# Routed expert tiles: the projections of one tile ahead of the output of the one before, and 128-row tiles in the gated stage

### What does this kernel compute?

```python
# block 0: "gated" experts, plus one shared expert for all tokens
routed = xf[tok_idx] * scores_sorted[:, None]           # 4096 rows, sorted by expert
for e in range(8):
    m = (expert_ids == e)[:, None]
    h = silu(routed @ w1[e].T) * (routed @ w3[e].T)     # three 256 x 256 matrices
    out_r = out_r + where(m, h @ w2[e].T, 0)
out = (silu(xf @ sw1.T) * (xf @ sw3.T) @ sw2.T).at[tok_idx].add(out_r * scores_sorted[:, None])

# block 1: "plain" experts
for e in range(8):
    m = (se == e)[:, None]
    h = h + where(m, gelu(xd @ w_in[e] + b_in[e]), 0)   # two 256 x 256 matrices, two biases
    y = y + where(m, h @ w_out[e] + b_out[e], 0)
```

### What was edited?

- `TILE`, `TB` and `ROUTED_TILES` become arguments: the gated stage is called with tiles of 128 rows, of which there are 4096 / 128 + 7 = 39; the plain stage keeps 23 tiles of 256. The slot groups `NH` of the gated router go from 46 to 39.
- Weight buffers: five (gated) and four (plain) for the routed tiles instead of two; the shared expert keeps its own.
- `hT` and `sg` become double. PE's order becomes: transposes of `i + 2`, projections of `i + 1`, output of `i`. ACT and DVE follow the same order.
- With 128-row tiles each tile has one gather, one store of 128 KB, and two transposes; there are eight `xin` buffers of half the size.

```diff
-TILE = 256
-TB = TILE // P
-ROUTED_TILES = K * T // TILE + E - 1
+tiles_of = lambda rows: K * T // rows + E - 1
...
-        self.NH = NH = E * CAP // P if kind == "softmax2" else ROUTED_TILES * TB
+        self.tile, self.NT = tile, tiles_of(tile)
+        self.NH = NH = E * CAP // P if kind == "softmax2" else self.NT * tile // P
...
+    TILE, TB, N = tile, tile // P, tiles_of(tile)
-    N = ROUTED_TILES
-    NX = 4
+    NX = 8 // TB
+    NW = 5 if gated else 4
...
-        sg, hT = sb("sg", [P, DC, TILE]), sb("hT", [P, DC, TILE])
+        sg, hT = ([sb(f"{n}{p}", [P, DC, S]) for p in range(2)] for n in ("sg", "hT"))
...
                 for i in range(N):
-                    p = i % 2
+                    p = i % NW
...
-                    if i >= 2:
-                        sp.wait_ge(u_ready if gated else h_ready, i - 1)
+                    if i >= NW:
+                        sp.wait_ge(u_ready if gated else h_ready, i - NW + 1)
                     sp.dma_start(wbuf[p][:, 0:W2], matrices[:, 0:W2]).then_inc(w_in[p], 16)
-                    if i >= 2:
-                        sp.wait_ge(o_ready, i - 1)
+                    if i >= NW:
+                        sp.wait_ge(o_ready, i - NW + 1)
                     sp.dma_start(wbuf[p][:, W2:WCOLS], matrices[:, W2:WCOLS]).then_inc(w2_in[p], 16)
...
-                turn_tile(0)
-                for i in range(N):
+                def gate_up(i):
                     p = i % 2
                     pe.wait_ge(xT_ready, i + 1)
-                    pe.wait_ge(w_in[p], 16 * (i // 2 + 1))
+                    pe.wait_ge(w_in[i % NW], 16 * (i // NW + 1))
...
                     for c in range(DC):
-                        last = project(pe, p_g[p][:, c, :], w1[p], xT[p], c * P)
+                        last = project(pe, p_g[p][:, c, 0:TILE], w1[i % NW], xT[p], c * P)
...
-                    if i + 1 < N:
-                        turn_tile(i + 1)
+
+                def rows_out(i):
+                    p = i % 2
                     pe.wait_ge(h_ready, i + 1)
-                    pe.wait_ge(w2_in[p], 16 * W2_DMAS * (i // 2 + 1))
+                    pe.wait_ge(w2_in[i % NW], 16 * W2_DMAS * (i // NW + 1))
...
                     for t in range(TB):
-                        last = project_rows(pe, p_o[p][:, t, :], hT, w2[p], t)
+                        last = project_rows(pe, p_o[p][:, t, :], hT[p], w2[i % NW], t)
                     last.then_inc(o_ready, 1)
+                turn_tile(0)
+                turn_tile(1)
+                gate_up(0)
+                for i in range(N):
+                    if i + 2 < N:
+                        turn_tile(i + 2)
+                    if i + 1 < N:
+                        gate_up(i + 1)
+                    rows_out(i)
...
-                copy_turned(0)
-                for i in range(N):
+                def hidden(i):
                     p = i % 2
                     a.wait_ge(g_ready, i + 1)
                     if gated:
-                        if i >= 1:
-                            a.wait_ge(h_ready, i)
-                        a.activation(sg[:], p_g[p], ACT.Silu).then_inc(sg_ready, 1)
+                        if i >= 2:
+                            a.wait_ge(h_ready, i - 1)
+                        a.activation(sg[p][:, :, 0:TILE], p_g[p][:, :, 0:TILE], ACT.Silu).then_inc(sg_ready, 1)
...
+                copy_turned(0)
+                copy_turned(1)
+                hidden(0)
+                for i in range(N):
+                    if i + 2 < N:
+                        copy_turned(i + 2)
                     if i + 1 < N:
-                        copy_turned(i + 1)
+                        hidden(i + 1)
                     if i >= 1:
                         store(i - 1)
...
+                def product(i):
+                    p = i % 2
+                    v.wait_ge(sg_ready, i + 1)
+                    v.wait_ge(u_ready, i + 1)
+                    if i >= 2:
+                        v.wait_ge(o_ready, i - 1)
+                    elif i == 0:
+                        v.wait_ge(o_s, B)
+                    v.tensor_tensor(hT[p][:, :, 0:TILE], sg[p][:, :, 0:TILE], p_u[p][:, :, 0:TILE], ALU.mult).then_inc(h_ready, 1)
...
-                    scale(0)
-                    scale(1)
+                    for i in range(3):
+                        scale(i)
+                    product(0)
                 for i in range(N):
...
+                        if i + 3 < N:
+                            scale(i + 3)
+                        if i + 1 < N:
+                            product(i + 1)
                     v.wait_ge(o_ready, i + 1)
```

More of the change, by code:

```diff
@@ L500, in routing_state, with __init__ @@
     sh.weight = sb("weight", [P, KT])
-    sh.tile_expert = sb("tile_expert", [1, ROUTED_TILES], I32)
+    sh.tile_expert = sb("tile_expert", [1, tiles_of(P)], I32)
 class Router:
     LO_CHUNKS = 4
-    def __init__(self, nc, ctx, sh, signals, name, kind, gate, bias, attn, rows, banks, keep):
+    def __init__(self, nc, ctx, sh, signals, name, kind, gate, bias, attn, rows, banks, keep, tile=2 * P):
         sb = lambda n, shape, dt=F32: ctx.enter_context(nc.sbuf_tensor(f"{name}_{n}", shape, dt))
@@ L775, in vector_place @@
         else:
-            v.tensor_scalar(tiles[:], self.p_tot, TILE / 2 - 0.5, 1.0 / TILE, ALU.add, ALU.mult)
+            v.tensor_scalar(tiles[:], self.p_tot, self.tile / 2 - 0.5, 1.0 / self.tile, ALU.add, ALU.mult)
             v.drain()
@@ L832, in vector_source, with tiled_experts @@
         v.drain().then_inc(self.source_ready, 1)
-def tiled_experts(nc, sh, name, gate, kind, attn, rows, obuf, wts, bias=None, b_out=None):
+def tiled_experts(nc, sh, name, gate, kind, attn, rows, obuf, wts, tile, bias=None, b_out=None):
+    TILE, TB, N = tile, tile // P, tiles_of(tile)
     gated = kind == "sigmoid"
-    N = ROUTED_TILES
-    NX = 4
+    NX = 8 // TB
+    NW = 5 if gated else 4
     WCOLS = wts.shape[2]
@@ L843, in tiled_experts @@
         sem = lambda n: signals(f"{name}_{n}")
-        wbuf = [sb(f"w{p}", [P, WCOLS]) for p in range(2 + gated)]
+        wbuf = [sb(f"w{p}", [P, WCOLS]) for p in range(NW + gated)]
         w1 = [w[:, 0:DC * D].rearrange("p (c n) -> p c n", c=DC) for w in wbuf]
@@ L847, in tiled_experts @@
         w2 = [w[:, W2:WCOLS].rearrange("p (c n) -> p c n", c=DC) for w in wbuf]
-        SHARED, SHARED_AT = 2, (0, 1, 2, 3, 6)
-        bo = [sb(f"bo{p}", [P, D]) for p in range(2)] if not gated else None
+        SHARED, SHARED_AT = NW, (0, 1, 2, 3, 6)
+        bo = [sb(f"bo{p}", [P, D]) for p in range(NW)] if not gated else None
         xin = [sb(f"xin{p}", [P, TB, D]) for p in range(NX)]
         xT = [sb(f"xT{p}", [P, DC, TILE]) for p in range(2)]
-        sg, hT = sb("sg", [P, DC, TILE]), sb("hT", [P, DC, TILE])
+        sg, hT = ([sb(f"{n}{p}", [P, DC, S]) for p in range(2)] for n in ("sg", "hT"))
         y = [sb(f"y{p}", [P, TB, D]) for p in range(2)]
@@ L863, in router_banks @@
                     bank[7][:, 0:NV * NH].rearrange("p (a n) -> p a n", a=NV))
-        router = Router(nc, ctx, sh, signals, name + "r", kind, gate, bias, attn, rows, router_banks, gated)
+        router = Router(nc, ctx, sh, signals, name + "r", kind, gate, bias, attn, rows, router_banks, gated, tile)
         x_in = [sem(f"x_in{p}") for p in range(NX)]
-        w_in, w2_in = ([sem(f"{n}{p}") for p in range(2)] for n in ("w_in", "w2_in"))
+        w_in, w2_in = ([sem(f"{n}{p}") for p in range(NW)] for n in ("w_in", "w2_in"))
         stored = [sem(f"stored{p}") for p in range(2)]
@@ L1012, in _ @@
                             a.wait_ge(h_s, b)
-                        a.activation(sg[:], p_g[0], ACT.Silu).then_inc(sg_s, 1)
+                        a.activation(sg[0][:], p_g[0], ACT.Silu).then_inc(sg_s, 1)
                         if b >= 1:
```

63 lines of the change are left out of this document (29 added, 34 removed).

### What did one profiled run look like?

The page is one execution under the profiler, slowest core; times in us unless marked ns, Lnnn a source line. Parts: engine busy times, 40 slices in busy tenths (PEclk is TensorE's granted clock), DMA queues, the critical chain, the costliest instruction groups (busy, mean ns, idle before and its releaser), DMA issues. The chain is left out here.

```text
span 1997.0 us, 28016 instructions
## 1 busy us (share of the span) xinstructions
PE 1593.1 (80%) x9314; PEld 1247.0 (62%) x9316; DVE 1119.0 (56%) x3119; ACT 740.0 (37%) x2060; POOL 390.2 (20%) x508
## 2 busy tenths in 40 slices
PE   2888978999699787748859898499999867888375
PEld 1777847777588455437648687277878655555232
DVE  4777746232476677641136654533333277888686
ACT  0222321111111699512213243134232136899243
POOL 3000012431531000123264000221000081010000
PEclk8999988999899899969969899699999989999688
DMA  4000021566110000138711000423222140000001
GB/s 126 1 0 0 0 89 47 156 208 187 53 32 11 1 2 2 57 91 253 210 56 33 1 1 15 159 74 114 88 73 69 33 133 9 1 2 2 0 0 42
DMA packets 72351, 121.45 MB, mean 61 GB/s; under 512 B 16800, under 2 KB 46624, under 8 KB 70176
## 3 DMA queue, kind: packets, MB, share of 16 engines
q1 hardware_dynamic: 39296, 64.25, 10.6%
q0 software_dynamic: 11712, 32.00, 5.8%
q10 hardware_dynamic: 21216, 23.60, 3.3%
HBM read 94.12 MB, written 25.69 MB: 60 GB/s over the span
## 5 line engine op out<-in xcount | busy, mean ns | idle before, releaser
L2674 PE MATMUL x_bank<-x_xT,x_wf 128*128 128x320 f32 x512 | 140.7, 436 | 1.4 <-ACT x_xT L2696 1.4
L2685 PE MATMUL x_bank<-x_wp,x_hT 128*128 128x256 f32 x640 | 140.3, 380 | 1.1 <-DVE x_hT L2737 1.1
L123 PE MATMUL x_bank<-x_w,x_hT 128*128 128x256 f32 x432 | 109.8, 397 | 30.7 <-ACT x_hT L1041 11.3
L2685 PEld LDWEIGHTS x_bank<-x_wp,x_hT 128*128 128x128 f32 x640 | 121.0, 190 | 19.0 <-DVE x_hT L2737 3.0
L2038 ACT ACTIVATE a_pr<-a_pr,a_negmax 128x256 f32<-128x256 f32 x256 | 127.1, 502 | 8.4 <-POOL a_negmax L1883 5.1
L115 PE MATMUL x_bank<-x_xT,x_w 128*128 128x256 f32 x552 | 128.7, 383 | 1.4 <-ACT x_xT L1022 1.4
L2674 PEld LDWEIGHTS x_bank<-x_xT,x_wf 128*128 128x128 f32 x512 | 98.1, 192 | 42.0 <-ACT x_xT L2696 1.8
L2711 ACT ACTIVATE x_r<-x_bank 128x320 f32<-128x320 f32 x128 | 55.9, 437 | 174.2 <-PE x_bank L2674 174.2
L115 PEld LDWEIGHTS x_bank<-x_xT,x_w 128*128 128x128 f32 x552 | 105.7, 192 | 16.9 <-ACT x_xT L1022 2.0
L2737 DVE TENSOR_TENSOR x_hT<-x_r 128x320 f32<-128x320 f32 x128 | 63.0, 492 | 94.7 <-ACT x_r L2711 94.7
L2450 ACT ACTIVATE a_pr<-a_pr,a_negmax 128x128 f32<-128x128 f32 (+1 forms) x256 | 113.4, 449 | 5.5 <-DVEq L2543 2.3
(11 more groups left out here) (598 smaller groups left out, 3609.9 us busy)
## 6 DMA issues: line engine op xcount, KB each, us to landing
x_w<-L_ffn_experts SPq DMA_DIRECT2D x23, 512.0 KB, 4.1
x_w<-L_ffn_experts SPq DMA_DIRECT2D x46, 256.0 KB, 3.4
slot_results<-x_y ACTq DMA_DIRECT2D x46, 256.0 KB, 4.5
x_wf<-L_ffn_c_fc SPq DMA_DIRECT2D x8, 1024.0 KB, 6.2
x_wp<-L_ffn_c_proj SPq DMA_DIRECT2D x8, 1024.0 KB, 4.8
x_w<-L_ffn_experts SPq DMA_DIRECT2D x23, 257.0 KB, 4.0
slot_results<-x_y ACTq DMA_DIRECT2D x8, 640.0 KB, 6.3
x_bo<-L_ffn_b_out SPq DMA_DIRECT2D x23, 128.0 KB, 3.4
```

The costliest lines, as they stand in the source:

```text
L123: last = pe.matmul(out, xT[:, c, t * P:(t + 1) * P], w[:, c, :], start=(c == 0), stop=(c == chunks - 1))
L2674: last = pe.matmul(p_g[n % GB], wf[p][:, c, f * P:(f + 1) * P], xT[p][:, c, half * HALF:(half + 1) * HALF], start=(c == 0), stop=(c == DC ...
L2685: last = pe.matmul(p_o[t % 2], hT[:, f, t * P:(t + 1) * P], wp[p][:, f, :], start=(f == 0), stop=(f == FC - 1))
```

### How long did it take before?

| | |
|---|---|
| median of 3 runs | 2000.69 us (1993.92 to 2001.75) |
| profiled execution, its own time | 1998.74 us |
| its span, first to last instruction | 1997.0 us |
| mean granted TensorE clock | 0.924 |
| PE busy | 1593.1 us (80%) |
| weight loads busy | 1247.0 us (62%) |
| DVE busy | 1119.0 us (56%) |
| ACT busy | 740.0 us (37%) |
| POOL busy | 390.2 us (20%) |
| moved by DMA | 121.45 MB, mean 61 GB/s |

### What did the forecast say?

PE was taken to bind, with DMA second. Terms -17.9 + 1.8 - 25.5 - 2.0 - 1.6 = -45.2 us took the profiled 1998.7 to 1953.5, stated as 1954.5 us since the median lies above that execution; range 1943 to 1980.

### What happened to the run time?

Faster: a run takes 2.3% less time than it did.

The changed kernel takes **1951.66 us** (median of 4 runs, 1950.65 to 1954.66) against 2000.26 us for the kernel before (1993.92 to 2001.75): a ratio of 0.9765, 95% interval 0.9742 to 0.9789. 1954.5 was predicted. The profiled execution took 1950.83 us, with a span of 1948.8.

What follows compares the result with a forecast made beforehand.

Steps and rivals of the forecast that it cites:

- case A: Whole kernel: the forecast as reckoned, 1954.5 us, with its own range 1947 to 1966; chance 0.63.
- The wait for `hT` goes: Both stages: a set of projections (1.7 to 3.5 us) covers about 1.1 us of ACT and DVE work.
- Plain tiles: Plain stage: a tile falls from 4.65 to PE's own 3.87 us, -17.9 us over 23 tiles.
- Start of the plain stage: Plain stage: the first projection stands behind tile 1's transposes, 888.2 in place of 886.43, costing +1.8 us.
- Gated tiles: Gated stage: 39 tiles of 3.05 us in place of 23 of 6.28, -25.5 us.
- jitter between PE and DMA: Gated stage: 0.05 us a tile added because PE's 3.00 and DMA's 2.95 us almost tie.
- DMA: Gated stage: at 356 GB/s a tile's 1.049 MB takes 2.95 us, just under PE's 3.00.
- Rival B: Both stages: DMA binds at today's cost per packet, 3.64 us a gated tile, 1980 us in all; chance 0.19.
- D: Both stages: DMA saturates at 250 GB/s, 4.20 us a gated tile, 2017 us in all; chance 0.06.
- Router: Gated stage's router: lists shrink from 46 to 39 columns a choice, -2.0 us.
- Start and end of the gated tiles: Gated stage's ends: one more transpose pair, a shorter last copy and store, -1.6 us.
- Rival C: Gated stage: weight loads hide wholly and DMA keeps up, 2.75 us a tile, 1943 us in all; chance 0.12.

Runs made afterwards that it cites:

- e1: The changed kernel with the old order (projections of i, transposes of i + 1, output of i), everything else kept: 1990.51 us.
- e5: The changed kernel with two weight buffers in both stages, all else kept: 2071.1 us.
- e11: The changed kernel with four result buffers `y` in the gated stage and three weight buffers in both stages: 1967.46 us.
- e9: e3 with the first projection ahead of tile 1's transposes and the plain stage's later weight loads held until tile 0 is transposed: 1952.02 us.
- e3: The changed kernel with four result buffers `y` in the gated stage in place of two: 1945.27 us.
- e7: e3 with every load of the gated projections' matrices done a second time into its own buffer, PE waiting for both: 1976.88 us (one run).
- e12: e9 without its hold-back of loads, with GpSimd's clearing of a_vz in the unchanged attention stage cut into eight MEMSETs: 1953.26 us.
- e6: The changed kernel loading only 32 of the output matrices' 512 columns from tile 5 of the gated stage on: 1950.77 us.

### Where the prediction held and where it missed, by its own steps

The time and its side were right, and so was case A's mechanism; one step failed and some terms were mis-sized. That the time came within 3 us is in part luck, as errors of opposite sign met.

**The wait for `hT` goes.** No L123 in the steady tiles of either stage waits, as predicted, and e1 brings the wait back with 0.35 us recorded and 0.62 us a tile lost.

**Plain tiles.** 3.87 taken, 3.90 measured; PE binds, as said.

**Start of the plain stage.** +1.8 taken, +3.3 measured (first transposes to first projection 5.11 us, before 1.80). The mechanism was right, the term mis-sized: the wait for tile 1's rows was reckoned with 3.94 us from the second gather's issue to PE's release, and it was 854.92 - 848.87 = 6.05. With four buffers, four sets of weights stand beside the first gathers in place of two; the median landing of a gather in these 14 us went from 3.7 to 5.1 us. A duration from a trace with fewer loads was used for a moment with more. The experiments bear this out: the same gather takes 4.19 us with two buffers (e5), 4.92 with three (e11), and 4.25 with four when the later sets are held back (e9). The stage as a whole still came out as reckoned, -15.8 against -16.1, since first and last tiles lost more than the steady pace had it: the interval of 5.35 us after the first tile and the wait of 0.93 in the last are gone too.

**Gated tiles.** 3.05 taken, 3.01 measured in the mean, but by two errors of opposite sign; the agreement is luck. PE's part was taken as 3.00 and is 2.87: short projections cost 0.111 us and not 0.120. That is the upper of the two values from L1571; the prediction stayed near L2287's 0.122, and took the 0.124 of the 41-column run for the price of a load, which it is not, as here each projection has its own load in 0.111. The rule of the Trainium skill that the prediction weighed (TensorE: Matmul & The Clock Gate, section Back-to-back issue gap, 81 ns) would have given 1.30 us for the 16, and 1.78 were measured. Above PE's part I allowed 0.05 for jitter between PE and DMA, and 0.14 were lost. That is the step that failed: "All are covered, by 1 us or more; a wait in one of these queues matters only if it exceeds that." It counted the busy time of DVE (under 2.1 of 3.05 us) and not what DVE waits for. The copy's wait for the store, 58.4 us in sum, is in no term; e3 removes it and the time falls by 6.4 us.

**DMA.** The 356 GB/s over 342 to 346 us served as the capacity, 2.95 us a tile. It is not the capacity: e3 moves 365 GB/s at 2.87 us a tile with PE never waiting, and e7, with more weights in its mix, 403. How far below PE's 2.87 the DMA's own time lies stays open, between nothing and the 0.27 us that 403 GB/s would give. Rival B's price of 3.64 us a tile and D's 250 GB/s were shares and rates of a kernel with two buffers, and no ceiling: the changed kernel needs 3.01 us a tile at 332 GB/s. The figure of the Trainium skill (DMA: Bandwidth & Descriptors, section Bandwidth), 341 GB/s for a transfer of 1 MB, is also under what was measured here for many smaller ones queued together. The right reading is the other way round: a rate of a stretch is a lower bound of the capacity unless the share is at 1 *and* an engine waits for data.

**Router** -2.0 taken, -3.0 measured: PE's wait fell from 7.34 to 5.94 us; of the other 1.6 us, 0.4 come after the 32 slot matmuls begin, and the rest was not taken apart.

```profile
316.29 8.00 DVE L799 TENSOR_TENSOR x0r_in_tile<-x0r_hit,x0r_parts 128x1248 bf16<-128x1248 bf16 x5
...
326.30 3.78 PE L123 MATMUL x_bank<-x_w,x_hT 128*128 128x256 f32 x8 [5.94 <-DVE x_hT L1079]
```

**Start and end of the gated tiles.** -1.6 taken; the stage's -29.2 less 39 x 3.01 - 144.4 = -27.0 leaves -2.2.

The sum of the predicted terms was -45.2 us, that of the changed stages in the profile -3.0 - 29.2 - 15.8 = -48.0. Rival C's 2.75 us a tile was as near to PE's real part (2.87) as the forecast's 3.00, but what PE's real pace gave, 0.13 us a tile, the `y` buffers took back (5.4 us in sum).

### What carries over to other kernels?

When a stage is made faster, go through every buffer whose release hangs on a DMA and set landing time over tile time against the number of copies: results need this as much as weights (two `y` for a store of 5.2 us at 2.87 us a tile cost 6.4 us, two weight buffers 119 us). A queue's busy time does not show its waits, and a wait of one engine passes to whatever stands behind it in program order. And before an experiment without effect is called "no effect", compare unchanged stages too: a saving can be real and be lost 20 us later. (This rests on one profiled execution of each kernel.)

### What did the runs show of the hardware?

DVE's float32 copy from SBUF to SBUF stands still while GpSimd clears memory: 8.03 us in place of 0.29, ending 0.16 us after the MEMSET, and also across eight MEMSETs in a row (8.28 us, in e12). Instructions with two tensor inputs went on beside the same MEMSET in the changed kernel, where a TENSOR_SCALAR of two columns did not (POOL's MEMSET runs to 493.31 there, and the TENSOR_SCALAR to 493.34):

```profile
486.36 6.95 POOL L2271 MEMSET a_vz<- 128x8192 f32 x1
...
486.67 1.83 DVE L2505 SCALAR_TENSOR_TENSOR h<-a_gathered,weight,h 128x256 f32<-128x256 f32 x4
...
489.82 3.52 DVE L2515 TENSOR_SCALAR a_mv<-a_mv 128x2 f32<-128x2 f32 x1
```

The Trainium skill (SBUF — State Buffer, section SBUF: two separate sides) says that GpSimd and DVE share a pair of ports under an exclusive lock, held for a whole instruction by whichever starts first, and that it concerns DVE's two-port modes and, against a GpSimd operation that reads, two tensor inputs. The traces agree with the lock and with which instructions pass beside a MEMSET. That it ends with each instruction e12 does not bear out, as the copy stood through eight. That the first to start gets it they do not show either: the copy is recorded ahead of GpSimd's first MEMSET and loses, though starts on POOL are rough. Whether it happens is a matter of timing. In all 14 profiles of this case the copy is recorded first: in four of them by 0.56 to 0.65 us (e1, e6, e9, e12), and it stands until 0.14 to 0.16 us after the last MEMSET; in the other ten by 0.88 to 1.99 us, and it takes 0.29. So a change can cost 4.5 us in a stage that it does not touch, by moving two engines against each other.

A float32 projection instruction of 128 columns with its own 128x128 weight load costs 0.111 us at full clock, 0.51 of the 0.216 that 256 columns cost, although as many weights are loaded for it. Each load is recorded with 0.19 us, so it runs beside the matmul before. By the shorter runs in the earlier trace rows I had expected the load to show.

A store of 128 KB takes 4.9 to 5.2 us in the median while 332 to 339 GB/s are moved in all, 5.2 at 253 (e6, a DMA share of 0.83), and 3.6 at 190 (e5, a share of 0.60), with 1.7 us as the shortest: it is slow before the engines are full.
